# A seven-product piece more in the first pair, and low parts formed by ScalarE and an accumulating transfer

### What is the reference?

```python
def _L0_gnn_ref(x, adj, t, weight):
    ts = t[0]
    support = x @ weight
    return (1.0 - ts) * support + ts * (adj @ support)
x = _layernorm(x + _L0_gnn_ref(x, adj, L0_gnn_t, L0_gnn_weight), axis=-1)
```

### Which lines change?

In the first pair piece 7 becomes a seven-product piece. For pieces 8, 10, 12 and 14 of that pair, two of the four blocks of the low part are made in another way: ScalarE writes minus the rounded raw value in the place of the low part, and a transfer issued by GpSimd adds the raw value to it there; TensorE waits for it halfway through the piece, and so does the load that reuses the raw buffer. The loads of x^T in the first pair move from pieces 6 to 9 to pieces 10 to 13, those of t and of the weight from piece 5 to piece 11, and the high part of the weight is made in the second pair.

```diff
--- before.py
+++ after.py
@@ -33,11 +33,13 @@
 
 SA, SB, SC = range(3)
 F4, F5, F6, F7 = range(4)
-SEVEN = ((9, 11, 13), (3, 5, 7, 9, 11, 13), (3, 5, 7, 9, 11, 13), (3, 5, 7, 9, 11))
+SEVEN = ((7, 9, 11, 13), (3, 5, 7, 9, 11, 13), (3, 5, 7, 9, 11, 13), (3, 5, 7, 9, 11))
 
 
 FORMED = (5, 7, 9, 11, 13, 3)
 LATE = FORMED[-1]
+
+CARRIED = (8, 10, 12, 14)
 
 RAW = 3
 SLOTS = 4
@@ -51,9 +53,8 @@
 RSTD_AT = 6
 NORM_AT = 7
 HALF = ROW_TILES // 2
-XT_AT = 6
-SCALE_AT = XT_AT + BLOCKS
-W_AT = 9
+XT_AT = (10, 6, 6, 6)
+W_LOAD_AT = 11
 DRAIN = 2
 LAST = PIECES - 3
 ROWS_A, ROWS_B = slice(0, COLS // 2), slice(COLS // 2, COLS)
@@ -173,6 +174,8 @@
         t_made = sem("t_made")
         sum_steps = sem("sum_steps")
         sums_made = sem("sums_made")
+        minus_hi_made = sem("minus_hi_made")
+        carried = {k: sem(f"carried{k}") for k in CARRIED}
         hi_made = sem("hi_made")
         lo_made = sem("lo_made")
         used = sem("used")
@@ -249,6 +252,8 @@
                     return
                 if n >= RAW:
                     sp.wait_ge(lo_made, LO[divmod(n - RAW, PIECES)])
+                if n - RAW in CARRIED:
+                    sp.wait_ge(carried[n - RAW], 16)
                 if q == 0 and k in HALVED:
                     for i, blocks in enumerate(OF_TILE):
                         sp.dma_start(adj_raw[:, n % RAW, blocks, :],
@@ -261,7 +266,7 @@
             for q in range(PAIRS):
                 for k in range(PIECES):
                     load(q, k)
-                    if q == 0 and k == HEAD + 2:
+                    if q == 0 and k == W_LOAD_AT:
                         sp.dma_start(t_col[:, :], t.rearrange("(a b) -> a b", a=1)
                                      .broadcast_to((P, 1))).then_inc(t_landed, 16)
                         sp.dma_start(w_raw[:, :].rearrange("p (h f) -> p h f", h=HALVES),
@@ -273,14 +278,23 @@
                             sp.wait_ge(stored, (q - 1) * 16)
                         load_rows(q - 1, 4 * k)
                         load_rows(q - 1, 4 * k + 2)
-                    if XT_AT <= k < XT_AT + BLOCKS:
+                    if XT_AT[q] <= k < XT_AT[q] + BLOCKS:
                         if q > 0:
                             sp.wait_ge(lo_made, LO[q - 1, "z"])
-                        sp.dma_start(z[:, k - XT_AT, :], xt[q, :, k - XT_AT, :]).then_inc(xt_landed, 16)
+                        sp.dma_start(z[:, k - XT_AT[q], :], xt[q, :, k - XT_AT[q], :]).then_inc(xt_landed, 16)
 
             sp.wait_ge(stored, (PAIRS - 1) * 16)
             for r in range(0, ROW_TILES, 2):
                 load_rows(PAIRS - 1, r)
+
+        @block.gpsimd
+        def _(pool):
+
+            for i, k in enumerate(CARRIED):
+                s = SLOT[0, k] % SLOTS
+                pool.wait_ge(minus_hi_made, i + 1)
+                pool.dma_start(adj_lo[:, s, OF_TILE[1], :].bitcast(F32), adj_raw[:, k % RAW, OF_TILE[1], :],
+                               accum_op=ALU.add).then_inc(carried[k], 16)
 
         @block.scalar
         def _(act):
@@ -309,6 +323,9 @@
                 if s >= SLOTS:
                     act.wait_ge(used, s - SLOTS + 1)
                 s = s % SLOTS
+                if q == 0 and k in CARRIED:
+                    nc.scalar.activation(adj_lo[:, s, OF_TILE[1], :], adj_raw[:, n % RAW, OF_TILE[1], :], ACT.Copy,
+                                         scale=-1.0).then_inc(minus_hi_made, 1)
                 if k not in SEVEN[q]:
                     nc.scalar.activation(adj_hi[:, s, :, :], adj_raw[:, n % RAW, :, :], ACT.Copy).then_inc(hi_made, 1)
                     return
@@ -386,13 +403,13 @@
                         f_high(LATE)
                     if k == SEVEN[q][-1] + DRAIN:
                         keep_p1(q)
-                    if k == SCALE_AT:
+                    if k == XT_AT[q] + BLOCKS:
                         scale_xt(q)
-                    if q == 0 and k == W_AT:
+                    if q == 0:
+                        continue
+                    if q == 1 and k == 0:
                         act.wait_ge(w_landed, 16)
                         nc.scalar.activation(w_hi[:, :], w_raw[:, :], ACT.Copy).then_inc(w_hi_made, 1)
-                    if q == 0:
-                        continue
                     if k == Z_AT:
                         z_high(q - 1)
                     if k == RSTD_AT:
@@ -478,6 +495,12 @@
                         dve.wait_ge(hi_made, HI[q, k] - 1 + i)
                         nc.vector.tensor_tensor(adj_lo[:, s, blocks, :], adj_raw[:, n % RAW, blocks, :],
                                                 adj_hi[:, s, blocks, :].bitcast(F32), ALU.subtract).then_inc(lo_made, 1)
+                    return
+
+                if q == 0 and k in CARRIED:
+                    dve.wait_ge(hi_made, HI[q, k])
+                    nc.vector.tensor_tensor(adj_lo[:, s, OF_TILE[0], :], adj_raw[:, n % RAW, OF_TILE[0], :],
+                                            adj_hi[:, s, OF_TILE[0], :].bitcast(F32), ALU.subtract).then_inc(lo_made, 1)
                     return
 
                 seven = k in SEVEN[q]
@@ -651,7 +674,7 @@
                     if k == SEVEN[q][-1] + DRAIN:
                         drain(q)
                     if q == 0:
-                        if k == XT_AT:
+                        if k == XT_AT[q] + BLOCKS - 1:
                             dve.wait_ge(t_landed, 16)
                             nc.vector.tensor_scalar(one_minus_t[:, :], t_col[:, :], -1.0, 1.0, ALU.mult,
                                                     ALU.add).then_inc(t_made, 1)
@@ -838,6 +861,11 @@
                     plain(q, k, BY_TILE[2:]).then_inc(used, 1)
                     return
                 pe.wait_ge(lo_made, LO[q, k])
+                if q == 0 and k in CARRIED:
+                    plain(q, k, BY_TILE[:2])
+                    pe.wait_ge(carried[k], 16)
+                    plain(q, k, BY_TILE[2:]).then_inc(used, 1)
+                    return
                 plain(q, k).then_inc(used, 1)
 
             for q in range(PAIRS):
```

### What does the profiler show before the change?

The page is one execution under the profiler, slowest core; times in us unless marked ns, Lnnn a source line. Parts: engine busy times, 40 slices in busy tenths (PEclk is TensorE's granted clock), DMA queues, the critical chain, the costliest instruction groups (busy, mean ns, idle before and its releaser), DMA issues.

```text
span 371.0 us, 4277 instructions
## 1 busy us (share of the span) xinstructions
PE 363.3 (98%) x1710; PEld 303.0 (82%) x1710; DVE 319.6 (86%) x360; ACT 202.8 (55%) x189; POOL 0.2 (0%) x4
## 2 busy tenths in 40 slices
PE   8999999999999999999999999999999999999993
PEld 4888888788898888888888888888889888888892
DVE  4788799999999998858999997985998998869586
ACT  5767567742735787454343598553363458654012
POOL 0000000000000000000000000000000000000000
PEclk9999999999999999999999999999999999999999
DMA  7999865568374795676624668559356458674002
GB/s 215 394 401 403 341 227 204 215 224 322 142 229 168 239 325 197 212 309 249 226 115 147 254 243 309 197 215 351 131 196 228 168 198 321 223 278 171 2 0 113
DMA packets 19667, 84.42 MB, mean 228 GB/s; under 512 B 2240, under 2 KB 3008, under 8 KB 11712
## 3 DMA queue, kind: packets, MB, share of 16 engines
q1 hardware_dynamic: 18496, 79.70, 59.1%
q10 hardware_dynamic: 1152, 4.46, 3.1%
HBM read 79.95 MB, written 4.19 MB: 227 GB/s over the span
## 4 chain that ended last, share of the span: by engine, by line
PE 79%; DVE 9%; DMA 6%; issue 2%; SPq 1%; ACT 1%; DVEq 0%; ACTq 0%
PE banks L746 73%; DMA adj_raw<-adj_cols 6%; PE banks L816 5%; DVE adj_lo L485 3%; PE banks L876 1%; DVE adj_sum L447 1%; SPq L248 1%; DVE adj_lo L490 1%; DVE x_lo L514 1%; DVE adj_lo L467 1%; DVE adj_sum L450 1%; DVE adj_raw L453 1%; ACT adj_hi L313 1%; SPq L234 0%; PE banks L857 0%
## 5 line engine op out<-in xcount | busy, mean ns | idle before, releaser
L746 PE MATMUL banks<-adj_hi,x_hi 128*128 128x512 f32 (+1 forms) x400 | 153.2, 383 | 0.3 <-DVE adj_lo L485 0.3
L746 PE MATMUL banks<-adj_lo,x_hi 128*128 128x512 f32 (+1 forms) x400 | 153.1, 383 | 0.0
L746 PE MATMUL banks<-adj_hi,x_lo 128*128 128x512 f32 (+1 forms) x400 | 153.1, 383 | 0.0
L485 DVE TENSOR_TENSOR adj_lo<-adj_raw,adj_hi 128x2048 fp32r<-128x2048 f32 x57 | 130.0, 2286 | 19.1 <-ACT adj_hi L313 14.3
L313 ACT ACTIVATE adj_hi<-adj_raw 128x2048 fp32r<-128x2048 f32 x39 | 74.4, 1914 | 44.6 <-PE banks L746 22.2
L746 PEld LDWEIGHTS banks<-adj_hi,x_hi 128*128 128x128 f32 x400 | 75.2, 188 | 15.3 <-issue 0.6
L746 PEld LDWEIGHTS banks<-adj_hi,x_lo 128*128 128x128 f32 x400 | 75.2, 188 | 14.6
L746 PEld LDWEIGHTS banks<-adj_lo,x_hi 128*128 128x128 f32 x400 | 75.2, 188 | 14.5
L315 ACT ACTIVATE adj_hi<-adj_raw 128x1024 fp32r<-128x1024 f32 x20 | 21.2, 1059 | 32.9 <-PE banks L746 31.7
L321 ACT ACTIVATE adj_hi<-adj_sum 128x1536 fp32r<-128x1536 f32 x20 | 29.8, 1489 | 14.5 <-PE banks L746 14.5
L490 DVE TENSOR_TENSOR adj_lo<-adj_sum,adj_hi 128x1536 fp32r<-128x1536 f32 x20 | 35.0, 1751 | 1.2 <-ACT adj_hi L321 1.2
(11 more groups left out here) (88 smaller groups left out, 300.4 us busy)
## 6 DMA issues: line engine op xcount, KB each, us to landing
adj_raw<-adj_cols SPq DMA_DIRECT2D x59, 1024.0 KB, 4.8
rows_x<-x_rows SPq DMA_DIRECT2D x31, 256.0 KB, 6.0
z<-x_cols SPq DMA_DIRECT2D x16, 256.0 KB, 5.1
adj_raw<-adj_cols SPq DMA_DIRECT2D x12, 256.0 KB, 6.9
out<-rows_x ACTq DMA_DIRECT2D x3, 1024.0 KB, 4.1
adj_raw<-adj_cols SPq DMA_DIRECT2D x4, 512.0 KB, 8.5
out<-rows_x ACTq DMA_DIRECT2D x1, 768.0 KB, 3.3
rows_x<-x_rows ACTq DMA_DIRECT2D x2, 128.0 KB, 4.7
```

The source lines that it names most:

```text
L485: nc.vector.tensor_tensor(adj_lo[:, s, :, :], adj_raw[:, n % RAW, :, :], adj_hi[:, s, :, :].bitcast(F32), ALU.subtract).then_inc(lo_made, 1)
L746: mm = nc.tensor.matmul(ps, wp, ap[:, s, b, cols], start=(first and i == 0), stop=(last and i == 2))
```

### What were the times without the change?

| what | before |
|---|---|
| median of 3 runs (lowest to highest) | 372.81 us (372.33 to 373.51) |
| the profiled execution: time, span | 372.79 us, 371.0 us |
| TensorE matmul busy | 363.3 us, 98% |
| VectorE busy | 319.6 us, 86% |
| ScalarE busy | 202.8 us, 55% |
| granted TensorE clock, mean | 0.999 |
| HBM rate over the span; from 20 to 30 us; from 50 to 60 us | 227; 400; 220 GB/s |
| a 1 MB load of adj, issue to landing, median | 4.8 us |

### What was predicted before the run?

TensorE was taken as the limit past the start, with VectorE's chain just closing up to piece 12. Three matmuls (0.68 us) and a 0.3 us wait saved, at most 0.98 us, less 0.3 to 0.4 us slip: 372.2 us, range 371.5 to 373.6.

### Faster or slower?

Slower: a run takes 1.8% more time than it did.

The changed kernel takes 379.2 us (median of 6 runs, 377.72 to 381.54) against 372.65 us for the kernel before in the same runs. The ratio is 1.0177, 95% interval 1.0155 to 1.0198: slower by 6.5 us, where 372.2 us was forecast. The profiled execution took 379.34 us, its span is 377.5 us (before 371.0 us).

The account below looks back on a forecast made before the run.

Parts of the forecast that it names:

- The accumulating transfers are hidden: First pair: the accumulating transfers and ScalarE's four extra passes were expected to cost TensorE no time.
- some ten us of room: Time from a free slot to TensorE's second half of the piece, set against 4.8 us for a load twice the size.
- piece 7 would land about 1.3 us earlier: Weight and one x^T block, 0.5 MB, no longer go ahead of piece 7; its sums start at about 33.3 us.
- VectorE's balance: VectorE's chain from piece 7's sums to piece 12's low part: 33.3 + 36.1 = 69.4 us, against TensorE's 69.35 us.
- The gain of three matmuls: The change removes three matmuls from TensorE, 0.68 us; with the 0.3 us wait gone, at most 0.98 us won.
- The slower case: Transfer over ten us, or piece 7 no earlier: TensorE waits at 6, 8, 12, one or two us; 374.3 us; slower 0.18.

### Why was the prediction wrong?

The main cause of the 6.5 us is the accumulating transfers, and above all that of piece 10. It landed 12.6 us after its issue. Until then it kept a raw buffer that VectorE had left 5.3 us before, and the load of piece 13 waited for that buffer. VectorE, which works in order, stood 4.37 us at the sums of piece 13 with the low part of piece 12 behind them, and TensorE waited 2.0 us for that part, besides 3.3 us directly for two of the transfers (pieces 10 and 14). After the 2.0 us wait its clock was down for 3.5 us, another 1.65 us. With piece 10's transfer alone taken out the kernel took 373.7 us instead of 379.2 us, with all four taken out 375.6 us, and with all four left in and piece 7 back at eight products 378.7 us.

- **"The accumulating transfers are hidden" was the step that failed.** It set some ten us of room against 4.8 us, the time of a load of twice the size. The room was there: the transfer of piece 10 went out 10.3 us before TensorE would have needed it. The transfers were too long for it. The four transfers of 512 KB took 5.7, 12.6, 12.6 and 11.1 us. The 4.8 us was the wrong row to size them by, for two reasons. An accumulation costs twice the engine time of a copy: with a plain copy in its place the queue needed 5.2 us of all 16 engines for 2.10 MB instead of 11.3 us, the packets of the transfer of piece 10 took 3.1 us instead of 7.4 us, and the kernel took 373.9 us. And ahead of its first packet this transfer waited 4.8 us (the copy 5.0 us); that was 1.8 us with the loads of x^T, weight and t put back to where they were.

  Busy engines alone do not explain the size: from 40 to 60 us the DMA share was 64% before and 93% after, but the transfer that took 5.7 us ran from 40 to 45.7 us, with the engines fully busy, and the one that took 12.6 us at 85%.

  The Trainium skill says in "DMA: Bandwidth & Descriptors", section "Issuing engines are not separate DMA queues", that transfers of the sync, scalar and GpSimd queues run on the same 16 DMA engines and interleave. The trace agrees: from 57 to 59 us the packets of the software queue took 55.9% and those of the hardware queue 54.9% of the engines' time, and the load of piece 12, in flight then, took 9.3 us instead of 4.8 us. The fit on that page of the Trainium skill for a transfer issued by GpSimd (section "Anatomy of one DMA") gives an estimate of 2.0 + 0.524/0.436 = 3.2 us for 512 KB; the plain copies came to 3.4 us at best and 8.6 us at worst, the accumulations to no less than 5.6 us, so the measurement decides.
- **The room was counted for one user of the transfer only.** The ten us were the time until TensorE's second half of the piece. The same transfer is also a reader of the raw buffer, and there its time counts against the load of the piece three further on. There it had only until VectorE was through with piece 10, from 51.41 to 58.75 us, 7.3 us, and the load behind it feeds VectorE, which was the limit up to piece 12.
- **The late loads were counted for what they leave, not for where they go.** That piece 7 would land about 1.3 us earlier held (it was 1.6 us): its sums began at 32.96 us, forecast 33.3 us. But 1.25 MB went into the stretch of the transfers. With the loads put back the kernel took about 374.7 us, while with the late loads alone, no transfers and piece 7 at eight products, it took 372.4 us. So they cost beside the transfers and not alone.
- **VectorE's balance held as far as it went.** Forecast was that its part of piece 12 would be ready at 69.4 us. It came at 73.67 us, 4.37 us of which is the wait for piece 13; without it the end is 69.3 us. Its instructions took as long as before beside the transfers, 1.22 us for the large sum and 2.28 us for a whole low part. With the transfers taken out the chain came out about as counted, too: 3.2 us of waits and 375.6 us. The gain of three matmuls, 0.68 us, stands in the sum and is outweighed.
- **The slower case was named but sized too small.** A transfer over ten us was the forecast's way to the slow side, at 374.3 us. It had TensorE wait at pieces 6, 8 and 12, for one or two us. The waits came at pieces 10, 12 and 14, of 2.1, 2.0 and 1.2 us (for piece 14 its load had taken 11.9 us and its transfer took 11.1 us), and the slower case had no term for the raw buffer, through which the one at piece 12 came, nor for the clock: after the 2.0 us wait eight matmuls ran at a granted clock of 0.5 (1.2 GHz) and took 1.65 us more than at 2.4 GHz. With the loads put back, a wait of 1.3 us at the same place was followed by no such fall.

What stays open: why the first packet of a transfer ran up to 5.7 us after its issue. In the 4.8 us ahead of that of piece 10 the loads' packets took 68.9% of the engines' time, from 53 to 55 us only 39.9%, so full engines are not the whole reason. Nor does any run part the raw buffer that piece 10's transfer held from TensorE's direct wait for it: with the transfer both are gone. That the held buffer set the time up to piece 12 is read from the trace of the changed kernel.

### What carries over to other kernels?

To move work from a busy engine to a transfer is only worth it with the transfer's time in the stretch where it will run, for the operation it does (here the accumulation took twice the engine time of the copy), and against each buffer it holds, not only against its reader. In a kernel whose engines work in order, ask what stands behind the instruction that the buffer feeds. And loads moved to make room in one place should be checked at the place where they land.

### What did the runs show of the hardware that was not expected?

- The same SBUF-to-SBUF transfer of 512 KB makes 272 packets with the addition and 144 without, and 5.4 against 2.5 us of all 16 engines per MB.
- GpSimd's issuing instruction is longer with the addition: 1.19 us against 0.72 us (the first of a run 1.32 against 0.84 us).
- From the issue of a GpSimd transfer to its first packet it was 1.8 to 6.5 us beside the loads of adj, about the same for a copy (1.3 to 5.0 us), and no packet of it ran in that time even where the engines were 39.9% busy.
- The granted clock fell to 1.2 GHz after some waits of TensorE and not after others. It fell after the wait of 2.0 us at 73.8 us here (it had waited 2.1 us ten us before) and, with the transfers alone, after 3.4 us at 75.4 us; each time seven or eight matmuls started 0.43 us apart. It stayed at 2.4 GHz after single waits of 1.3, 1.8, 1.9 and 2.2 us in the other runs. Which waits bring it down was not tested.
